# Where the cross queries' remainder stands: behind the first maximum of the next self half instead of at the end of the cross half

## The chip, the cores and the metric

The kernel runs on one core of a Trainium2 chip. The time is the device time of the core in microseconds (us), median of several runs; lower is better. TensorE does the matmuls, VectorE, ScalarE and GpSimd the work around them, and SP (SyncE) issues most of the DMA transfers.

## The reference

A decoder block over 64 sequences of 128 tokens with 128 features, in float32: self attention, cross attention over a context of 77 tokens, and a mixture of 8 experts with 2 chosen for each token.

```python
x = x + self_attention(layernorm(x))            # 16 heads of 8, softmax, Wff, bff
x = x + cross_attention(layernorm(x), ctx)      # q = h @ Wq.T + bq; k, v from ctx; mask; Wo, bo
x = x + experts(layernorm(x))                   # top 2 of 8, gelu(h @ W1 + b1) @ W2 + b2
```

The change concerns `q` of the cross attention alone.

## The kernel before

Four sequences form a block, so there are 16 blocks (`NB`), and one block has 512 query columns (`T`). Every engine runs a program written out by hand: `steps` calls `body(t, par)` for t = -3 to 17. Each call has a *self half* (VectorE and TensorE form the maxima of the self scores of block t+1, while ScalarE and TensorE run the self attention of block t) and a *cross half* (maxima of the cross scores of block t-1, cross attention of block t-2). In each half a loop over `u` goes through 19 steps; step u does one of 16 units, that is, four heads of one sequence, and then calls `in_x(u)` (self half) or `in_y(u)` (cross half), where the small work of other stages is hung in by hand. The order in each engine's queue is the order of this code; engines wait for one another on semaphores.

The scores take bf16 operands. So that they keep float32 accuracy, queries and keys are split in three bf16 parts. For the cross queries of block t this goes as follows:

- TensorE, cross half, step 16: `product("cq", t, ...)` multiplies into the PSUM bank `wb[1]` (L1579).
- ScalarE, step 17: `first("cq", t, bq_c)` writes the first part, bf16 (L828).
- VectorE, step 18: `remainder("cq", t, bq_c)` subtracts it from the bank and writes the rest to `rest["cq"]`, which is the same tile as `rest["q"]` (L1089). It signals `drained["cq"]`, which frees the bank `wb[1]`. Ahead of it stands a wait for `part3["q"]` of block t+2, the last reader of that tile.
- ScalarE, behind its whole cross half: `second("cq", t)` waits for `drained["cq"]` and writes the second part (L839).
- GpSimd, last in its body: `third("cq", t)` writes the third part (L622).
- SP, last in its body: `dump("cq", t)` writes the parts to DRAM (L392); early in the next body `stack_cross` reads them back in the layout that the scores want, with twelve transfers for keys and queries (L424). They are needed in the next cross half.

The next self half begins right behind this. VectorE's `maxima` takes `tensor_reduce` of unit 0 (L1099) and then calls `in_x(0)`, which is `divide("c", t-3, 0)`: a reciprocal (L1110) and a product (L1112) on the first half of the transposed output of an older cross block. Unit 1 and `divide("c", t-3, 1)` follow. TensorE's queue has: scores of unit 0 (L1602); the transposes `outputs_T("c", t-3, 0)` into `wb[0]` (L1662); scores of unit 1 and shifted scores of unit 0 (L1613); `outputs_T("c", t-3, 1)` into `wb[1]`, which `claim` lets start only when the bank's last user is drained; scores of unit 2, which wait for the first maximum, and so on. ScalarE's `attend` takes the exponential of unit 0 (L857) in step 1. The maxima themselves are later turned into a row and put under the stacked cross queries by three small transfers on ScalarE's queue (`fold`, L835).

Which self half follows which cross half is counted below by the iteration t: the seam from iteration t to t+1 carries the remainder of block t.

Of the kernel before, what the change touches and what calls it, by code (L numbers as in the profile page):

```python
# [35 lines left out]
NB = B // NS  # L36
# [65 lines left out]
def program(nc, x, ctx_in, mask, Wq, Wk, Wv, Wff, bff, xWq, xbq, xWk, xbk, xWv, xbv, xWo, xbo,  # L102
            Wp, WpT, sim, temp, W12, out):
    ctx = ExitStack()
    with ctx:
        place_of = {}

        def sb(name, shape, dt=F32):
            tile = ctx.enter_context(nc.sbuf_tensor(name, shape, dt))
            place_of[name] = nc.sbuf_base - prod(shape[1:]) * (2 if dt == BF16 else 4)  # L110
            return tile
# [4 lines left out]
        def sem(name, per=1):  # L116
            return Steps(ctx.enter_context(nc.semaphore(name)), per)
# [24 lines left out]
        bq_c, bk_c = sb("bq_c", [128, 1]), sb("bk_c", [128, 1])  # L142
# [130 lines left out]
        part3 = {n: sem(f"{n}_part3") for n in part1}  # L273
# [73 lines left out]
        def gate_of(t):  # L347
            return LAST_GATE if t == NB + 1 else GATE
# [12 lines left out]
        def on_(b):  # L361

            return not isinstance(b, int) or 0 <= b < NB
# [8 lines left out]
        def wait_block(engine, s, b, k=None):  # L372

            if on_(b):
                engine.wait_ge(s.sem, s.val(b, k))
# [5 lines left out]
        with nc.Block() as block:  # L381
# [430 lines left out]
            def _(act):  # L812
# [55 lines left out]

                def body(t, par):
                    def in_x(u):  # L870
                        if 2 <= u < 2 + NS and on_(t + 2):
                            normalise("1", t + 2, xin, u - 2)
                        if u == 4 and on_(t - 3):
                            evac(onT["c"][:], "onT_c", t - 3, 1)
                        if u == 5 and t >= NB and on_(t - 2):
                            evac(parts["cm"][:], "cm", t - 2, 0, rows=3 * H)
                        if u == (5 if t < NB else 7) and on_(t - 1):
                            if t == 1:
                                act.wait_ge(preset["cv"].sem, 4)
                            act.wait_ge(filled["cv"].sem, filled["cv"].val(t - 1))  # L880
                            nc.scalar.activation(in_pair(cvaug[1 - par])[0:SC, :, :, 0:DH],
                                                 wb[0][0:SC, :].rearrange("p (q g i) -> p q g i", g=NG, i=DH),
                                                 ACT.Copy).then_inc(drained["cv"].sem, 1)
                        if u == 7 and t < NB and on_(t - 2):
                            evac(parts["cm"][:], "cm", t - 2, 0, rows=3 * H)
                        if u == (8 if t < NB else 6) and on_(t - 2):
                            fold(t - 2, cqs[par])
                        if u == 8 and on_(t + 2):
                            evac(xnT["1"][:], "x1T", t + 2, 0)
                        if u == 9 and on_(t):  # L890
                            evac(cT[:], "cT", t, 1, TC)
                        if u == 10 and on_(t + 2):
                            first("q", t + 2)
                        if u == 11 and on_(t):
                            wait_block(act, dumped["ck"], t - 1)
                            first("ck", t, bk_c)
                        if u == 12 and on_(t + 2):
                            second("q", t + 2)
                        if u == 13 and on_(t + 2):
                            first("k", t + 2)  # L900
                        if u == 13 and on_(t):
                            second("ck", t)

                    def in_y(u):
                        if 0 <= u < 0 + NS and on_(t - 3) and t <= NB:
                            norm3(t - 3, u)
                        if u == 4 and on_(t):
                            evac(onT["s"][:], "onT_s", t, 1)
                        if u == gate_of(t)["turned"] and on_(t - 3):
                            turned(t - 3)  # L910
                        if u == 7 and on_(t + 1):
                            evac(parts["m"][:], "m", t + 1, 0, rows=3 * H)
                        if u in gate_of(t)["squares"] and on_(t - 3):
                            squares(t - 3, gate_of(t)["squares"].index(u))
                        if 10 <= u < 10 + NS and on_(t):
                            normalise("2", t, x2, u - 10)
                        if u == 13 and on_(t + 2):
                            if t + 2 == 0:
                                act.wait_ge(preset["v"].sem, 4)
                            act.wait_ge(filled["v"].sem, filled["v"].val(t + 2))  # L920
                            nc.scalar.activation(in_pair(vaug[par])[:, :, :, 0:DH],
                                                 wb[0][:].rearrange("p (q g i) -> p q g i", g=NG, i=DH),
                                                 ACT.Copy).then_inc(drained["v"].sem, 1)
                        if u == gate_of(t)["odds"] and on_(t - 3):
                            odds(t - 3)
                        if u == 15 and on_(t):
                            evac(xnT["2"][:], "x2T", t, 1)
                        if u == 17 and on_(t):
                            first("cq", t, bq_c)
                        if t in OPENED and u == OPENED[t][1] + 1:  # L930
                            high(OPENED[t][0])
                            if t == NB + 1:
                                split_w(LATE)

                    attend("s", t, 128, float(D) ** -0.5, in_x)
                    if t in BURSTS:
                        burst(*BURSTS[t])
                    attend("c", t - 2, SC, float(DH) ** -0.5, in_y)
                    if on_(t):
                        second("cq", t)  # L940
                    if t in BURSTS or t + 1 in BURSTS:
                        if t <= NB:
                            split_w(OPENED[t][0])
# [113 lines left out]
            def _(dve):  # L1057
# [58 lines left out]
                def add_residual(n, b, res, dst):  # L1116
# [6 lines left out]
                                            op=ALU.add).then_inc(drained[k].sem, 1)  # L1123
                    dve.wait_ge(drained[k].sem, drained[k].val(b))

                def choose(b):

                    dve.wait_ge(drained["pj0"].sem, drained["pj0"].val(b))
# [72 lines left out]

                def body(t, par):
                    def in_x(u):
                        if u < NO and on_(t - 3):
                            divide("c", t - 3, u)
                        if u in MASKS and on_(t - 1):
# [16 lines left out]
                    def in_y(u):  # L1223
# [15 lines left out]
                            weigh(t - 3)  # L1239
                        if u == gate_of(t)["route"] and on_(t - 3):  # L1240
                            route(t - 3)
                        if u == 18 and on_(t):
                            wait_block(dve, part3["q"], t + 2)
                            remainder("cq", t, bq_c)
                        if t - 3 == EARLY_BLOCKS - 1 and u == 17:
                            early_table(0)
                        if t - 3 == EARLY_BLOCKS and u < 10:
# [723 lines left out]
```

## Time and profile before

| | |
|---|---|
| median of 3 runs | 1115.98 us (1113.12, 1122.9, 1115.98) |
| profiled execution | 1114.53 us |
| its span | 1112.8 us, 30403 instructions |
| mean granted TensorE clock | 0.952 of full speed |
| busy: PE, PEld, DVE, ACT, POOL | 900.6, 660.6, 792.4, 795.2, 633.9 us |

PE is TensorE's matmuls, PEld its weight loads, DVE VectorE, ACT ScalarE, POOL GpSimd. The profiled execution takes 1.7 us around its span. The sixteen blocks with attention lie between about 100 and 740 us; the experts follow. A row names line, engine, operation, tiles written and read, and shape; in square brackets stands how long the engine was idle ahead of it and what ended that.

### The profile page before, as it was taken

To read this page: it belongs to the slowest core of one execution; us is meant where nothing else is said; L and a number is where in the kernel's file an instruction comes from. 1 tells how busy PE (TensorE), PEld (TensorE's weight loads), DVE (VectorE), ACT (ScalarE), POOL (GpSimd) and SP (SyncE) were. 2 spreads that over 40 slices of the span, in tenths; PEclk is the share of its full clock that TensorE was granted. 3 is DMA by queue.
4 is the path that set the end of the run, shared out by engine and by line. 5 is a ranking of instruction groups with operands and counts; after the bars stand their busy time and mean duration, and the time that the engine had idled before them with its cause. 6 is when DMAs were issued, how large, how long until landed. Compare 5 with 4: busy or idle time off the path is not lost.

```text
span 1112.8 us, 30403 instructions
## 1 busy us (share of the span) xinstructions
PE 900.6 (81%) x11109; PEld 660.6 (59%) x11109; DVE 792.4 (71%) x2163; ACT 795.2 (71%) x1652; POOL 633.9 (57%) x823
## 2 busy tenths in 40 slices
PE   2445878889999999889899888878889999999900
PEld 1233546666666666666566566656566778888700
DVE  2744656777887887877877877576468988888816
ACT  2124547778778878778878777777778999999900
POOL 2424233456776776666766754556467656676650
PEclk9998869999999999999999999999999999999955
DMA  3245786767677667677677672743324766665329
GB/s 87 48 128 115 151 132 139 157 115 162 142 140 157 144 141 155 144 124 157 135 147 160 142 131 66 174 86 94 93 76 141 207 196 196 201 195 176 100 85 368
DMA packets 107565, 158.82 MB, mean 143 GB/s; under 512 B 16766, under 2 KB 81937, under 8 KB 102809
## 3 DMA queue, kind: packets, MB, share of 16 engines
q1 hardware_dynamic: 94536, 134.28, 52.9%
q0 software_dynamic: 9168, 17.21, 5.2%
q10 hardware_dynamic: 3712, 5.38, 1.3%
q8 instruction: 89, 1.46, 0.6%
q14 instruction: 60, 0.48, 0.2%
HBM read 103.12 MB, written 53.78 MB: 141 GB/s over the span
## 4 chain that ended last, share of the span: by engine, by line
PE 49%; DVE 17%; issue 8%; DMA 7%; ACT 7%; POOL 7%; SPq 3%; ACTq 1%; POOLq 0%; DVEq 0%
PE pv L1627 8%; PE sc_m L1602 6%; PE wb L1579 5%; PE wb L1585 4%; PE wb L1574 4%; PE sc_a L1613 4%; DVE negm_m L1099 2%; PE pv L1856 2%; PE pv L1849 2%; PE pv L1850 2%; DVE on L1112 2%; DMA big<-y_d 2%; DVE negm_cm L1099 2%; DMA cbig<-parts_m 2%; ACT probs L857 1%
## 5 line engine op out<-in xcount | busy, mean ns | idle before, releaser
L857 ACT ACTIVATE probs<-sc_a 77x512 f32<-77x512 f32 (+1 forms) x512 | 302.1, 597 | 102.5 <-PE sc_a L1613 96.9
L643 POOL DMA_INDIRECT y_d<-yo,row x156 | 166.2, 1065 | 84.4 <-issue 37.0
L1099 DVE TENSOR_REDUCE negm_m<-sc_m 128x4 f32<-128x512 f32 x256 | 170.9, 683 | 48.4 <-PE sc_m L1602 45.7
L634 POOL DMA_INDIRECT xs_d<-xrow,slot_i x128 | 138.6, 1083 | 103.7 <-PE sc_a L1613 65.2
L1099 DVE TENSOR_REDUCE negm_cm<-sc_m 128x4 f32<-128x308 f32 x256 | 116.3, 471 | 77.6 <-PE sc_m L1602 76.2
L1627 PE MATMUL pv<-probs,big 128*32 128x128 f32 x4096 | 169.3, 285 | 2.5 <-issue 2.2
L1602 PE MATMUL sc_m<-qkbig 48*128 48x128 bf16 x1024 | 102.4, 232 | 51.1 <-DVE negm_m L1099 18.3
L1307 DVE TENSOR_TENSOR gl<-g,gh 128x512 fp32r<-128x512 f32 x156 | 107.0, 688 | 36.6 <-ACT g L1002 36.6
L1602 PEld LDWEIGHTS sc_m<-qkbig 48*128 48x128 bf16 x1024 | 60.2, 100 | 118.7 <-issue 59.6
L1627 PEld LDWEIGHTS pv<-probs,big 128*32 128x32 f32 x4096 | 99.0, 111 | 38.8 <-ACT probs L857 11.0
L1613 PE MATMUL sc_a<-qkbig 51*128 51x128 bf16 x1024 | 102.1, 226 | 8.0 <-ACT probs L857 7.8
L1613 PE MATMUL sc_a<-cbig 128*77 128x128 bf16 x1024 | 101.5, 224 | 1.9 <-ACT probs L857 1.5
L1602 PE MATMUL sc_m<-cbig 125*128 125x77 bf16 x1024 | 79.7, 201 | 14.7 <-DVE negm_cm L1099 8.4
L1602 PEld LDWEIGHTS sc_m<-cbig 125*128 125x128 bf16 x1024 | 60.2, 99 | 31.7 <-DVE negm_cm L1099 19.0
L1613 PEld LDWEIGHTS sc_a<-cbig 128*77 128x77 bf16 x1024 | 70.0, 119 | 4.8 <-ACT probs L857 3.7
L1856 PE MATMUL pv<-gl,vh 128*128 128x512 f32 x156 | 65.7, 421 | 3.8 <-DVE gl L1307 3.6
L1613 PEld LDWEIGHTS sc_a<-qkbig 51*128 51x128 bf16 x1024 | 59.6, 97 | 13.5 <-ACT probs L857 12.5
L622 POOL TENSOR_TENSOR parts_q<-rest_q,parts_q 128x512 bf16<-128x512 f32 x16 | 25.1, 1566 | 73.8 <-ACT parts_q L839 73.8
L1849 PE MATMUL pv<-gh,vh 128*128 128x512 f32 x156 | 61.9, 397 | 1.5 <-ACT gh L1002 1.4
L590 POOL TENSOR_SCALAR lnve<-lnmv 128x4 f32<-128x4 f32 x48 | 13.7, 284 | 86.0 <-DVE lnmv L1078 84.1
L1850 PE MATMUL pv<-gh,vl 128*128 128x512 f32 x156 | 61.3, 393 | 0.0
L1002 ACT ACTIVATE gh<-sc_m,bias 128x512 fp32r<-128x512 f32 x78 | 54.2, 695 | 9.0 <-issue 5.8
(214 smaller groups left out, 2296.2 us busy)
## 6 DMA issues: line engine op xcount, KB each, us to landing
wraw<-W_dram SPq DMA_DIRECT2D x39, 516.0 KB, 4.5
xg<-xs_d SPq DMA_DIRECT2D x39, 260.0 KB, 2.7
stk_q<-parts_q SPq DMA_DIRECT2D x16, 384.0 KB, 2.5
stk_k<-parts_k SPq DMA_DIRECT2D x16, 384.0 KB, 2.7
qkbig<-stk_q SPq DMA_DIRECT2D x32, 192.0 KB
qkbig<-stk_k SPq DMA_DIRECT2D x32, 192.0 KB
stk_cq<-parts_cq SPq DMA_DIRECT2D x16, 384.0 KB, 2.7
cbig<-stk_cq SPq DMA_DIRECT2D x32, 192.0 KB
```

What stands on the lines that cost most here:

```text
L634: nc.gpsimd.indirect_dma_start(out=xs_d, in_=xrow[b % 2][:, c // 2, c % 2, :], in_offset=None, out_offset=bass.IndirectOffsetOnAxis(ap=slo ...
L643: nc.gpsimd.indirect_dma_start(out=y12_d, in_=yo[i % NY][:, c, :], in_offset=None, bounds_check=2 * B * S - 1, oob_is_err=False, out_offse ...
L857: nc.scalar.activation(probs[e % 4][0:rows], sc_a[e % 2][0:rows], ACT.Exp, scale=scale)\
L1099: nc.vector.tensor_reduce(out=negm[n][:, s, HG * g + 4 * half:HG * g + 4 * half + 4], in_=sc_m[u % 2][:, 0:4 * cols].rearrange("p (j k) -> ...
L1307: nc.vector.tensor_tensor(out=gl[c], in0=g[c], in1=hi32(gh[c]), op=ALU.subtract).then_inc(gl_ok.sem, 1)
L1579: nc.tensor.matmul(wb[BANK[n]][:, 0:cols], lhsT, rhs, start=True, stop=True).then_inc(filled[n].sem, 1)
L1602: i = nc.tensor.matmul(sc_m[u % 2][:, j * cols:(j + 1) * cols], qst[rows, slot + j, s * S:(s + 1) * S], kst[rows, slot + j, s * cols:(s + ...
L1613: i = nc.tensor.matmul(sc_a[u % 2][0:cols, j * S:(j + 1) * S], kst[rows, slot + j, s * cols:(s + 1) * cols], qst[rows, slot + j, s * S:(s ...
L1627: i = nc.tensor.matmul(pv[s // 2][VW * c:VW * (c + 1), slot * S:(slot + 1) * S], va[:, HG * s + 4 * half + c, g, :], probs[u % 4][:, c * S ...
L1849: nc.tensor.matmul(o, vh[par][:, w], gh[c], start=(c == 0), stop=False)
L1850: nc.tensor.matmul(o, vl[par][:, w], gh[c], start=False, stop=False)
L1856: nc.tensor.matmul(y_banks[par][:], vh[par][:, c * 128:(c + 1) * 128], gl[c], start=False, stop=(c == FC - 1)).then_inc(w2_done.sem, 1)
```

## The change

The remainder of block t moves from step 18 of the cross half to the next self half, behind its first maximum and ahead of the first division; ScalarE's second part moves from behind the cross half to step 1 of the next self half, behind the first exponential. Both hold for blocks 0 to 14; block 15 keeps the old places. Nothing is added or left out.

```diff
 # ScalarE
                     def in_x(u):
+                        if u == 1 and on_(t - 1) and t < NB:
+                            second("cq", t - 1)
...
                     attend("c", t - 2, SC, float(DH) ** -0.5, in_y)
-                    if on_(t):
+                    if t == NB - 1:
                         second("cq", t)
 # VectorE
+                def last_queries(b):
+
+                    wait_block(dve, part3["q"], b + 2)
+                    remainder("cq", b, bq_c)
...
                     def in_x(u):
+                        if u == 0 and on_(t - 1) and t < NB:
+                            last_queries(t - 1)
                         if u < NO and on_(t - 3):
                             divide("c", t - 3, u)
...
-                        if u == 18 and on_(t):
-                            wait_block(dve, part3["q"], t + 2)
-                            remainder("cq", t, bq_c)
+                        if u == 18 and t == NB - 1:
+                            last_queries(t)
```

## Rows read from the trace of the kernel before

**Rows 1.** The page, part 4: shares of the chain that ended last, by engine.

```profile
PE 49%; DVE 17%; issue 8%; DMA 7%; ACT 7%; POOL 7%; SPq 3%; ACTq 1%; POOLq 0%; DVEq 0%
```

**Rows 2.** Groups by line: busy us, mean ns; idle before, releaser.

```profile
L1089 DVE SCALAR_TENSOR_TENSOR rest_q<-wb,bq_c,parts_cq 128x512 f32<-128x512 f32 x16 | 12.0, 751 | 26.6 <-ACT parts_cq L828 26.6
```

**Rows 3.** Chain that ended last, seam at 403 us: start, us, what.

```profile
402.89 0.70 ACT parts_cq L828
...
403.69 0.75 DVE rest_q L1089
404.44 0.60 DVE negm_m L1099
...
405.76 0.60 DVE negm_m L1099
...
406.65 0.44 DVE on L1112
```

**Rows 4.** Timeline of the same seam, all engines: start, us, instruction.

```profile
403.36 0.39 PE L1602 MATMUL sc_m<-qkbig 48*128 48x128 bf16 x4
403.69 0.75 DVE L1089 SCALAR_TENSOR_TENSOR rest_q<-wb,bq_c,parts_cq 128x512 f32<-128x512 f32 x1 [0.89 <-ACT parts_cq L828]
404.47 0.22 PE L1613 MATMUL sc_a<-qkbig 51*128 51x128 bf16 x1
404.47 0.63 ACT L839 ACTIVATE parts_cq<-rest_q 128x512 bf16<-128x512 f32 x1 [0.38 <-DVE rest_q L1089]
404.61 0.66 PE L1662 MATMUL wb<-ident,oT 128*128 128x128 f32 x4
405.01 1.28 ACT L857 ACTIVATE probs<-sc_a 128x512 f32<-128x512 f32 x2
405.18 1.15 POOL L622 TENSOR_TENSOR parts_cq<-rest_q,parts_cq 128x512 bf16<-128x512 f32 x1 [0.37 <-ACT parts_cq L839]
...
406.41 0.23 PE L1602 MATMUL sc_m<-qkbig 48*128 48x128 bf16 x1 [0.80 <-DVE negm_m L1099]
...
424.59 0.31 PE L1602 MATMUL sc_m<-cbig 125*128 125x77 bf16 x4
```

**Rows 5.** Timeline of TensorE and VectorE at the first of the two late seams.

```profile
530.74 0.38 PE L1602 MATMUL sc_m<-qkbig 48*128 48x128 bf16 x4 [0.19 <-issue]
530.80 0.75 DVE L1089 SCALAR_TENSOR_TENSOR rest_q<-wb,bq_c,parts_cq 128x512 f32<-128x512 f32 x1 [0.91 <-ACT parts_cq L828]
```

**Rows 6.** Timeline of VectorE and TensorE at the odd seams and cross halves.

```profile
113.44 3.47 DVE L1099 TENSOR_REDUCE negm_m<-sc_m 128x4 f32<-128x512 f32 x5 [4.46 <-PE sc_m L1602]
152.71 3.48 DVE L1099 TENSOR_REDUCE negm_m<-sc_m 128x4 f32<-128x512 f32 x5 [2.46 <-PE sc_m L1602]
173.86 0.30 PE L1602 MATMUL sc_m<-cbig 125*128 125x77 bf16 x4 [1.09 <-DMA cbig<-parts_m]
715.46 0.30 PE L1602 MATMUL sc_m<-cbig 125*128 125x77 bf16 x4 [1.44 <-DMA cbig<-parts_m]
```

**Rows 7.** Timeline of SP's queue: the dumps of blocks 0 and 1.

```profile
110.90 0.39 SPq L392 DMA_DIRECT2D stk_cq<-parts_cq  x1
152.18 0.38 SPq L392 DMA_DIRECT2D stk_cq<-parts_cq  x1
```

**Rows 8.** Windows: length, busy us by engine (PE, PEld, DVE, ACT, POOL), PEclk, DMA share, GB/s.

```profile
126.00:134.00 8.00, 7.59 (x133) 4.88 (x132) 6.43 (x12) 6.59 (x13) 4.56 (x6) 1.00 0.39 93
168.00:174.00 6.00, 4.50 (x91) 2.53 (x83) 3.92 (x7) 4.89 (x10) 4.36 (x6) 1.00 0.60 127
422.00:423.00 1.00, 0.59 (x12) 0.35 (x11) 1.00 (x3) 1.00 (x3) 1.00 (x2) 1.00 0.06 9
```

**Rows 9.** Chain that ended last: the row of maxima of iteration 2.

```profile
163.74 9.92 DMA cbig<-parts_m
```

**Rows 10.** Windows of iterations 7 and 8, columns as in rows 8.

```profile
402.89:444.44 41.55, 37.92 (x620) 27.27 (x624) 32.64 (x99) 33.55 (x77) 28.12 (x41) 1.00 0.70 145
444.44:488.80 44.36, 38.84 (x620) 28.00 (x623) 32.69 (x99) 33.65 (x77) 29.45 (x41) 0.96 0.70 140
```

## The prediction, made before the changed kernel was run

> **What bounds the kernel now.** I read the views from the whole to the seam. The chain of work that ended last is half TensorE, and its next share is VectorE [rows 1]: over the sixteen blocks each block runs a self half and a cross half in which the engines hand work to one another, and none is busy all the time. So a change at the seam between a cross half and the next self half counts only if it moves the chain there. The groups by line show what the change is about: VectorE's remainder of the cross queries stands idle for 26.6 us in 16 instances, always for ScalarE's first part of them [rows 2]. 7.3 us of that lie in the first instance, which has nothing to do behind it, so a later one waits some 1.3 us.
>
> The chain at one seam (block iteration 7 to 8) shows that the wait is on the path: product, first part (0.70 us), remainder (0.75), first maximum (0.60 until the next can start), first division, second maximum, second division, and only then TensorE again [rows 3]. The reader is to see that from 403.69 to 407.09 VectorE has no gap: remainder, two maxima, two divisions. What sets the end of this stretch is when VectorE can begin, and how much it has to do.
>
> **The change at a steady seam.** It takes nothing away. On VectorE it changes the order of two instructions, remainder (0.75) and first maximum (0.60): 1.35 from the start of the first to the start of the division [rows 3], and I take the same for the other order. On ScalarE the second part (0.63) goes behind the first exponential. So the question is only: could the first maximum start earlier than the remainder does now? Its scores come from TensorE, which issues them behind the product and the last value matmuls. They start at 403.36 and take 0.39, so they end at 403.75 [rows 4]. The remainder starts at 403.69. With the handover of 0.10 that the chain shows between ScalarE's end (402.89 + 0.70 = 403.59) and VectorE's start (403.69) [rows 3], the first maximum could start at 403.85: **0.16 us after** the remainder does now. The idle of VectorE ahead of the seam (0.89 us here) isn't filled, since both candidates for it hang on the same product. In the twelve seams of this kind (iterations 2 to 13) the scores end 0.06 or 0.07 after the remainder's start in nine, 0.13 in one, and 0.32 and 0.29 in the two late ones (one of each kind stands in [rows 4, 5]). The twelve add up to 1.35, so the sum is 1.35 + 12 x 0.10 = **2.5 us later**; without the handover 1.35.
>
> What is behind the reordered pair. The remainder frees the PSUM bank into which TensorE transposes the second half of the last cross output. That transpose stands in TensorE's queue ahead of the third scores. Now it starts at 404.61; in the changed kernel the remainder ends at 403.85 + 0.60 + 0.75 = 405.20, so the transpose starts near 405.3, 0.7 later, and takes 0.66 [rows 4]. The second division needs it only after the second maximum, at 405.76 + 0.60 + 0.16 = 406.52 [rows 3], so it is there half a microsecond early. TensorE's third scores, right behind the transpose, move by the same 0.7, but the fourth wait for the second maximum anyway: TensorE stands idle for 0.80 us there now [rows 4], and this cover holds the 0.7. If it were gone, the cost would be up to 0.7 per seam.
>
> ScalarE. The first exponential can start when its own scores end, at 404.47 + 0.22 = 404.69 plus a handover, some 0.25 earlier than now (405.01); the second part then follows, just when the remainder ends; the second exponential moves from 405.65 to about 406.45, behind the later transpose [rows 4]. From the third exponential on ScalarE waits for scores that VectorE's maxima let through, so I cost the delay at nothing; if that cover were gone it would be up to 0.6 per seam.
>
> GpSimd and the queues. GpSimd's third part, the dump of the three parts to DRAM on the SP queue, and the twelve stack-in transfers behind it move by about 0.9 us (second part 404.47 to 405.4). GpSimd waits for VectorE later in each self half, so its shares of the cross maxima, the residual and the row copies absorb this. The DMA engines have drained by 422 (share 0.06) and the next cross half needs the stacks at 424.59 [rows 4, 8]: 2.6 us of slack. Cost nothing.
>
> **The change at the odd seams.** In iterations 0 to 1 and 1 to 2 the next scores come late, because their operands are still in transit: the first maximum starts at 113.44 and 152.71, in both cases several microseconds after the remainder now [rows 6]. There the old order fills an idle stretch and the new one doesn't. VectorE then has five maxima back to back (3.47 us); the remainder goes into that run and costs 3.47 / 5 = **0.7 us** each. More can come by the queues: third part and dump move from 110.90 and 152.18 [rows 7] to behind the first maximum: 113.44 + 0.60 + 0.75 = 114.79, then 0.63 and 1.15 on ScalarE and GpSimd [rows 4] and a handover of 0.05 to 0.1 behind each, 116.75 and in the same way 156.0, so 5.9 and 3.9 us later, and SP's stack-in transfers with them. The first shift meets DMA engines with 8 x 0.61 = 4.9 us free between 126 and 134 [rows 8], so all but about 1 us is hidden, and the next seam waits for another transfer anyhow: I take 1.2 for this seam, bounds 0 and 5.9. The second shift meets 6 x 0.40 = 2.4 us free [rows 8], and at its end TensorE already waits 1.09 us for the row of maxima of the cross half [rows 6], a transfer of 9.92 us that ScalarE's queue issues while the stacks run [rows 9]. I take 2.0, nearer the shift less the free time (3.9 - 2.4 = 1.5) than its whole; bounds 0.7 and 3.9.
>
> By the Trainium skill (DMA: Bandwidth & Descriptors, section Issuing engines are not separate DMA queues) transfers started by ScalarE, SP and GpSimd run on the same 16 engines and interleave, whichever queue issued them. By that rule the row of maxima can't overtake the later stacks, which speaks for the upper ends, and the sum below would be about 7 us higher. The trace agrees as far as it goes: 9.92 us for three small transfers [rows 9].
>
> In iteration 14 to 15 there is no maximum to put first; VectorE's order stays. Only ScalarE's second part moves, by about 0.5, and the cross half after it waits 1.44 us for such a row too [rows 6]: 0.3 us, bounds 0 and 0.6. The last block keeps the old place.
>
> **The sum.** 2.5 + 1.2 + 2.0 + 0.3 = **6.0 us later**. The profiled execution took 1114.53 us, so the changed kernel would take 1120.5 in it; the median of the three runs lies 1.45 above the profiled one, which gives 1122. I forecast **1121 us**, between the two, 0.5% more. For this kernel 1% (11 us) is about what a measurement can tell from no change; the three runs alone lie 10 us apart. So: no change that can be measured, on the slow side. Its own range is 1114 to 1126: bounds of the odd seams, and one stretch of TensorE at 1.2 GHz more or fewer. Such a stretch lies in iteration 8, which took 44.36 us at a mean clock of 0.96 where iteration 7 took 41.55 at 1.00 [rows 10], 2.8 us.
>
> **The rivals.**
> (a) *Faster: the early maximum counts.* If the path ran from the first maximum through the third scores instead of through VectorE's whole queue, the maximum that starts 0.59 earlier (404.44 in the chain, 403.85 then) would give 12 x 0.59 = 7.1 us, or ScalarE's earlier first exponential 12 x 0.25 = 3.0; with little cost at the odd seams about **1109**. Against it: the chain goes through both divisions [rows 3], and the third scores sit behind the transpose that now waits longer. Chance 0.13.
> (b) *Slower: the bank.* The transpose that waits for the remainder holds TensorE's queue 0.7 us per seam. It decides if the 0.80 us of idle behind it isn't free, for example because the second exponential (0.6 to 0.8 late) holds the values that follow. 12 x 0.7 = 8.4 on top of the odd seams' 3.5: **1127**. Chance 0.11.
> (c) *Slower: the queues of the odd seams.* The whole shifts count: 2.5 + 5.9 + 3.9 + 0.6 = 12.9, **1128**. For it: TensorE waits for exactly these transfers there. Against: the free DMA time. Chance 0.10. The rule cited above is its mechanism.
> (d) *Much slower: the clock.* The 0.80 us of idle at the seam becomes two pieces, one ahead of the transpose and one ahead of the fourth scores. If the clock fell at every steady seam as it did in iteration 8, that is 12 x 2.8 = 34 us on top: about **1155**. Against it: the idle in sum doesn't grow, and TensorE's clock stood at 1.00 through iteration 7 with it [rows 10]. Chance 0.05. The Trainium skill (TensorE: Matmul & The Clock Gate, section A second HAM failure mode: psum-queue depth-cycling) says that short idles between groups of matmuls, from cycling through PSUM banks, can make the clock go back and forth; no row of this seam shows it.
>
> **How the numbers follow.** The forecast has 0.61. Faster by over 1% (under 1104.8) would need more than all of (a): 0.02. Slower by over 1% (over 1127.1) takes (d), most of (c), half of (b) and a little of the forecast's own tail: 0.18. The rest, 0.80, is within 1%. The range takes in the forecast, (a) in its greater part, (b) and (c), and leaves out (d) and the far end of (a): 1111 to 1128.
>
> **What would show it.** In the changed profile the remainder should start about 0.6 after the first maximum, the first maximum about 0.15 later than the remainder did relative to the product's end, and the first division 0.1 to 0.2 later; VectorE's idle for ScalarE's first part should be near zero, and as much idle for TensorE's scores should stand in its place. The steady iterations should take 41.2 to 41.8 us as now. TensorE's transpose should show a wait for the remainder, and its idle for the second maximum should shrink by as much. At the odd seams the five maxima should be broken by the remainder, and the dumps should come 5.9 and 3.9 us later. I am wrong if the steady iterations get shorter (then the scores came sooner than the rows say, or something else set the pace), or longer by more than 0.5 (bank or clock), or if the early iterations grow by over 5 us.

## The result, and the profile after

The changed kernel took **1131.28 us** (median of 10 runs, 1127.57 to 1143.34) where the kernel before took 1116.6 in its ten (1113.12 to 1126.74). The ratio is 1.0127 [1.0086, 1.0168], so it is slower by 1.3%, some 14 us. The forecast was 1121, the range ended at 1128. The profiled execution took 1128.25 us (span 1126.5, mean granted clock 0.939 where before had 0.952), 13.7 more than the profiled one before.

I cut the time between 107 and 748 us into stretches, each from ScalarE's first part of one block to that of the next. They are numbered by the block whose first part begins them, as in [rows 10]: stretch 7 begins with the seam from iteration 7 to 8. Windows of the kernel before, columns as in [rows 8], for stretches 0, 1, 3, 4, 6 and 14 (8 stands in [rows 10]), and three pieces of stretch 0:

```profile
107.43:148.71 41.28, 29.55 (x380) 19.46 (x380) 26.06 (x61) 20.05 (x40) 14.14 (x20) 0.79 0.77 144
148.71:193.47 44.76, 36.94 (x564) 26.53 (x568) 26.35 (x61) 29.32 (x58) 15.14 (x24) 0.83 0.75 138
...
238.09:279.20 41.11, 37.61 (x620) 27.07 (x622) 32.63 (x99) 33.54 (x76) 26.69 (x40) 1.00 0.68 146
279.20:320.33 41.13, 37.62 (x620) 27.09 (x624) 32.77 (x99) 33.55 (x76) 28.15 (x41) 1.00 0.72 147
...
361.76:402.89 41.13, 37.64 (x620) 27.08 (x623) 32.61 (x99) 33.54 (x76) 28.32 (x41) 1.00 0.68 148
...
695.97:734.90 38.93, 33.32 (x534) 24.51 (x533) 21.71 (x74) 28.93 (x66) 22.05 (x30) 1.00 0.55 131
...
110.00:116.00 6.00, 2.65 (x36) 1.83 (x36) 2.46 (x4) 1.71 (x4) 3.20 (x3) 0.50 0.85 195
126.00:131.00 5.00, 4.65 (x77) 2.49 (x76) 4.60 (x8) 4.90 (x11) 1.73 (x2) 1.00 0.39 69
131.00:137.00 6.00, 4.60 (x74) 3.67 (x75) 4.61 (x12) 2.29 (x5) 3.43 (x7) 1.00 0.63 202
```

The same windows of the changed kernel, with stretch 8:

```profile
107.54:152.62 45.08, 30.51 (x380) 21.31 (x380) 26.43 (x61) 19.97 (x41) 14.55 (x20) 0.75 0.71 133
152.62:199.46 46.84, 36.23 (x564) 26.33 (x568) 26.38 (x61) 29.21 (x59) 15.62 (x24) 0.89 0.68 127
...
243.75:285.08 41.33, 37.68 (x620) 27.08 (x622) 32.76 (x99) 33.43 (x76) 26.27 (x40) 1.00 0.71 145
285.08:327.93 42.85, 39.15 (x620) 28.18 (x623) 32.75 (x99) 33.49 (x76) 28.21 (x41) 0.96 0.71 140
...
369.62:410.86 41.24, 37.70 (x620) 27.08 (x623) 32.70 (x99) 33.43 (x76) 28.11 (x41) 1.00 0.70 147
...
452.99:496.06 43.07, 38.96 (x620) 28.11 (x622) 32.70 (x99) 33.53 (x76) 28.48 (x41) 0.96 0.68 142
...
706.49:747.91 41.42, 36.54 (x534) 27.04 (x534) 22.76 (x74) 29.10 (x67) 22.43 (x30) 0.88 0.51 123
...
110.00:116.00 6.00, 4.25 (x54) 2.90 (x55) 4.52 (x7) 3.83 (x8) 2.53 (x3) 0.50 0.13 37
126.00:131.00 5.00, 4.56 (x94) 2.49 (x86) 4.12 (x8) 4.50 (x10) 3.24 (x4) 1.00 0.84 118
131.00:137.00 6.00, 0.01 (x1) 0.04 (x2) 0.00 (x0) 0.60 (x1) 1.90 (x5) 0.68 0.91 179
```

By stretches, the fifteen grew from 627.47 us in sum to 640.37, by 12.9. Stretch 0 gave 3.80 of it and stretch 1 2.08, together **5.9**. In the six steady stretches that ran at a clock of 1.00 in both kernels (3, 5, 6, 7, 9, 11; 3 and 6 are shown) the growth is 1.26 in sum, 0.21 each, which makes 2.5 for twelve; nearly half of the 1.26 is stretch 7 alone (0.58), the others lie between -0.02 and 0.26. The rest is stretch 14 with 2.5, where the clock was 0.88 after and 1.00 before, and stretches in which TensorE's granted clock had a mean of 0.95 to 0.97, so that it ran at 1.2 GHz for a while: 4, 10 and 12 in the changed kernel alone, 2 before alone, 8 and 13 in both.

**A steady seam after.** Timeline of the changed kernel, seam from iteration 7 to 8, columns as in [rows 4]:

```profile
410.86 0.69 ACT L828 ACTIVATE parts_cq<-wb,bq_c 128x512 bf16<-128x512 f32 x1 [0.79 <-PE wb L1587]
411.33 0.39 PE L1610 MATMUL sc_m<-qkbig 48*128 48x128 bf16 x4
411.76 0.69 DVE L1101 TENSOR_REDUCE negm_m<-sc_m 128x4 f32<-128x512 f32 x1 [1.03 <-PE sc_m L1610]
412.37 0.74 DVE L1091 SCALAR_TENSOR_TENSOR rest_q<-wb,bq_c,parts_cq 128x512 f32<-128x512 f32 x1
413.17 0.66 PE L1670 MATMUL wb<-ident,oT 128*128 128x128 f32 x4 [0.52 <-DVE rest_q L1091]
414.49 0.23 PE L1610 MATMUL sc_m<-qkbig 48*128 48x128 bf16 x1 [0.33 <-DVE negm_m L1101]
```

The scores still come 0.47 us behind the start of the first part, and VectorE begins 0.90 behind it where it began 0.80 behind it before [rows 3, 4]. The remainder follows 0.61 later. TensorE's transpose now waits 0.52 for it, and the idle of 0.80 ahead of the fourth scores [rows 4] has become 0.33. Those scores start 3.63 behind the first part; before it was 406.41 - 402.89 = 3.52. The seam is 0.11 later. In ten of the twelve steady seams this shift is 0.10 to 0.12, in the other two 0.27 (iteration 10 to 11) and 0.48 (13 to 14), 1.9 us in sum. In these two the first scores come 0.64 and 0.85 behind the first part. Before, scores that came as late as 0.73 (10 to 11) left the fourth at 3.52, since the remainder filled the time: the old order hides late scores and the new one passes them on. The groups by line say the same for all seams (busy, mean ns, idle ahead):

```profile
L1101 DVE TENSOR_REDUCE negm_m<-sc_m 128x4 f32<-128x512 f32 x256 | 171.1, 683 | 72.6 <-PE sc_m L1610 68.9
L1091 DVE SCALAR_TENSOR_TENSOR rest_q<-wb,bq_c,parts_cq 128x512 f32<-128x512 f32 x16 | 11.9, 744 | 1.3 <-ACT parts_cq L828 1.3
```

The wait of 26.6 us for the first part [rows 2] has gone to 1.3, and the maxima wait 68.9 us for their scores. Before, that was 45.7:

```profile
L1099 DVE TENSOR_REDUCE negm_m<-sc_m 128x4 f32<-128x512 f32 x256 | 170.9, 683 | 48.4 <-PE sc_m L1602 45.7
```

The wait changed its name and kept its length: 25.3 us less for the one, 23.2 more for the other.

**The odd seam after.** Timeline of VectorE, SP's queue and TensorE, stretches 0 and 1:

```profile
111.38 0.69 DVE L1101 TENSOR_REDUCE negm_m<-sc_m 128x4 f32<-128x512 f32 x1 [10.37 <-PE sc_m L1610]
111.98 0.74 DVE L1091 SCALAR_TENSOR_TENSOR rest_q<-wb,bq_c,parts_cq 128x512 f32<-128x512 f32 x1
112.64 2.67 DVE L1101 TENSOR_REDUCE negm_m<-sc_m 128x4 f32<-128x512 f32 x4
...
114.66 0.39 SPq L392 DMA_DIRECT2D stk_cq<-parts_cq  x1
...
121.45 2.40 SPq L424 DMA_DIRECT2D cbig<-stk_cq  x6
...
129.38 0.39 SPq L392 DMA_DIRECT2D stk_q<-parts_q  x1
...
136.99 0.42 PE L1610 MATMUL sc_m<-cbig 125*128 125x77 bf16 x4 [6.02 <-DMA cbig<-stk_cq]
...
157.65 0.38 SPq L392 DMA_DIRECT2D stk_cq<-parts_cq  x1
...
178.92 0.42 PE L1610 MATMUL sc_m<-cbig 125*128 125x77 bf16 x4 [3.96 <-DMA cbig<-parts_m]
```

The remainder does break the five maxima, as forecast. The dump leaves 7.12 us behind the start of the stretch, where it left 3.47 behind it before [rows 7]: 3.65 later. The DMA engines stand nearly idle in 110 to 116 (share 0.13, before 0.85), so 4.3 us of their time is put off. From 126 to 131, where they had been free (0.39), they are busy now (0.84) and take 2.25 us of it. But at 136.99 - 6.02 = 130.97 TensorE runs out of other work. It needs the stacked cross queries then, and waits 6.02 us for them. Meanwhile SP has issued the next block's dumps, and the share is 0.91 from 131 to 137, where it was 0.63. Before, the cross half began without such a wait (TensorE):

```profile
132.50 0.31 PE L1602 MATMUL sc_m<-cbig 125*128 125x77 bf16 x4
```

The chain that ended last runs through one of these dumps. Chain of the changed kernel, stretches 0 and 1 (start, us, what):

```profile
102.66 8.01 DMA qkbig<-parts_m
...
129.38 8.91 DMA stk_q<-parts_q
...
142.39 10.21 DMA qkbig<-stk_k
...
165.93 12.13 DMA cbig<-parts_m
```

The transfer that stands third here, in the chain before:

```profile
139.89 10.76 DMA qkbig<-stk_k
```

DMA issues between 105 and 160 us, last column the median us from issue to landing, for the dump of the self queries, before:

```profile
stk_q<-parts_q SPq DMA_DIRECT2D x1, 384.0 KB, 2.5
```

and after:

```profile
stk_q<-parts_q SPq DMA_DIRECT2D x1, 384.0 KB, 8.9
```

The late stack transfers thus hit twice: TensorE waits for them, and the dump behind them on SP's queue takes 6.4 us longer to land, which holds up the operands of the next self half (the last of them on the chain starts at 142.39 where it started at 139.89). The chain of this execution goes by the second of the two. In stretch 1 it goes by the row of maxima of the cross half, which takes 12.13 us where it took 9.92 [rows 9].

### The profile page after: what moved, and what is told of

Read it like the earlier page. It is cut to its first block, busy times and chain, and to the rows that moved or that the text cites. A ratio compares the mean times of both kernels' runs of the same rounds, so it can differ in the third digit from the quotient of the medians.

```text
span 1126.5 us, 30403 instructions
## 1 busy us (share of the span) xinstructions
PE 913.0 (81%) x11109; PEld 671.5 (60%) x11109; DVE 795.5 (71%) x2163; ACT 793.8 (70%) x1652; POOL 633.2 (56%) x823
## 4 chain that ended last, share of the span: by engine, by line
PE 51%; DVE 16%; issue 8%; DMA 8%; ACT 7%; POOL 7%; SPq 3%; ACTq 1%; POOLq 0%; DVEq 0%
PE pv L1635 8%; PE sc_m L1610 6%; PE wb L1587 5%; PE wb L1593 5%; PE sc_a L1621 4%; PE wb L1582 4%; PE pv L1864 2%; PE pv L1857 2%; PE pv L1858 2%; DVE on L1114 2%; DMA big<-y_d 2%; DMA cbig<-parts_m 2%; DVE negm_m L1101 2%; DVE negm_cm L1101 2%; ACT probs L857 2%
## 5 line engine op out<-in xcount | busy, mean ns | idle before, releaser
L1101 DVE TENSOR_REDUCE negm_m<-sc_m 128x4 f32<-128x512 f32 x256 | 171.1, 683 | 72.6 <-PE sc_m L1610 68.9
L1635 PE MATMUL pv<-probs,big 128*32 128x128 f32 x4096 | 171.7, 288 | 2.4 <-issue 2.4
L1621 PEld LDWEIGHTS sc_a<-qkbig 51*128 51x128 bf16 x1024 | 59.2, 97 | 12.9 <-ACT probs L857 12.2
```

What stands on the lines that cost most here:

```text
L1101: nc.vector.tensor_reduce(out=negm[n][:, s, HG * g + 4 * half:HG * g + 4 * half + 4], in_=sc_m[u % 2][:, 0:4 * cols].rearrange("p (j k) -> ...
L1621: i = nc.tensor.matmul(sc_a[u % 2][0:cols, j * S:(j + 1) * S], kst[rows, slot + j, s * cols:(s + 1) * cols], qst[rows, slot + j, s * S:(s ...
L1635: i = nc.tensor.matmul(pv[s // 2][VW * c:VW * (c + 1), slot * S:(slot + 1) * S], va[:, HG * s + 4 * half + c, g, :], probs[u % 4][:, c * S ...
```

## The experiments

All eleven beside the two kernels, with what the rest leans on. The dump's lateness is its issue on SP's queue less the start of the first part; lengths are from one profiled execution each. Ratios are against the kernel before in the same job (medians 1120.48 for the first four, 1121.15 for the next four, 1118.96 for the last three).

| kernel | dump of block 0, 1 after first part | stretch 0, 1 | median us | ratio |
|---|---|---|---|---|
| before | 3.47, 3.47 | 41.28, 44.76 | 1116.6 | |
| after | 7.12, 5.03 | 45.08, 46.84 | 1131.28 | 1.0127 [1.0086, 1.0168] |
| e1 new order from block 2 | 3.47, 3.46 | 39.01, 46.21 | 1125.08 | 1.0035 [1.0007, 1.0064] |
| e2 new order in blocks 0, 1 | 7.64, 3.61 | 48.03, 45.36 | 1132.29 | 1.0106 [1.0068, 1.0144] |
| e3 ScalarE's part alone | 7.75, 4.84 | 45.21, 44.47 | 1126.8 | 1.0078 [1.0049, 1.0108] |
| e4 VectorE's part alone | 8.98, 6.12 | 44.99, 46.98 | 1132.94 | 1.0138 [1.0090, 1.0185] |
| e5 new order in block 0 | 8.17, 3.47 | 47.57, 44.47 | 1126.68 | 1.0075 [1.0039, 1.0111] |
| e6 new order in block 1 | 3.47, 6.87 | 39.34, 48.19 | 1124.78 | 1.0037 [1.0006, 1.0067] |
| e7 old order, late dumps | 8.76, 6.61 | 44.90, 48.92 | 1128.79 | 1.0092 [1.0049, 1.0135] |
| e8 old order, VectorE filler | 3.47, 3.46 | 41.24, 46.46 | 1124.2 | 1.0024 [0.9997, 1.0051] |
| e9 ScalarE's part from block 2 | 3.47, 3.46 | 40.04, 43.39 | 1120.54 | 1.0007 [0.9974, 1.0040] |
| e10 e1 with early scores | 3.47, 3.46 | 40.23, 44.10 | 1115.41 | 0.9963 [0.9927, 0.9998] |
| e11 early scores, old order | 3.46, 3.46 | 38.76, 44.18 | 1116.81 | 0.9977 [0.9947, 1.0007] |

### Which blocks: e1, e2

Each place of the change is put under a set of blocks; the old places serve the others.

```diff
+ACT_NEW = range(2, NB - 1)      # e2: range(0, 2)
+DVE_NEW = range(2, NB - 1)      # e2: range(0, 2)
 # ScalarE
-                        if u == 1 and on_(t - 1) and t < NB:
+                        if u == 1 and on_(t - 1) and t - 1 in ACT_NEW:
                             second("cq", t - 1)
...
-                    if t == NB - 1:
+                    if on_(t) and t not in ACT_NEW:
                         second("cq", t)
 # VectorE
-                        if u == 0 and on_(t - 1) and t < NB:
+                        if u == 0 and on_(t - 1) and t - 1 in DVE_NEW:
                             last_queries(t - 1)
...
-                        if u == 18 and t == NB - 1:
+                        if u == 18 and on_(t) and t not in DVE_NEW:
                             last_queries(t)
```

Expected of e1: 

> The new order for blocks 2 to 14; blocks 0 and 1 keep the old places on both engines. Theory A (the queues at the start: in the first two iterations the dump and the stack-in transfers come late and run into the next ones; the rest is TensorE's clock): the first two iterations take 41.3 and 44.8 us as in the kernel before, and of the 14.7 us that the change cost about 6 are gone, so 8 to 9 above before (ratio near 1.0075). Theory B (the bank: TensorE's transpose waits for the remainder at each steady seam): 13 to 14 above before (ratio near 1.012).

Expected of e2: 

> The new order for blocks 0 and 1 alone. Theory A: 6 us above before (ratio near 1.005), all of it in the first two iterations (45.1 and 46.8 us instead of 41.3 and 44.8). Theory B: under 1.5 us above before, since these seams have no transpose that waits for the bank.

Measured: e1 is 0.35% slower (3.9 us, 0.8 to 7.2), e2 1.06% (11.9 us, 7.6 to 16.1). Both miss the sizes expected, 8 to 9 and 6. They add up to 15.8, the whole change to some 14. So by the timed runs two blocks of fifteen carry about three quarters of the loss, and the steady seams with the last one cost about what their forecast said (2.5 + 0.3). The traces place less in the two stretches: they are 5.9 us longer in the changed kernel and 7.4 in e2. The rest of e2's 11.9 isn't located; its stretches 2 to 12, which have the old order, took 468.9 us in its profiled execution and 461.7 before, with a granted clock of 0.93 to 0.96 in four of them, and of 0.96 in two before.

e1's fourth scores stand 4.3 us later than before in sum over its twelve steady seams, near the 3.9. About 3.2 of that comes from three seams (2, 10, 12) where the first scores come 1.11 to 1.63 behind the first part.

In e2 the dump of block 1 leaves on time (3.61): stretch 0 has become so long that the next self scores no longer come late. The start of e2's cross half in stretch 0 on TensorE shows the wait, and here the chain goes by the stack transfer itself:

```profile
139.72 0.42 PE L1612 MATMUL sc_m<-cbig 125*128 125x77 bf16 x4 [6.48 <-DMA cbig<-stk_cq]
```

```profile
126.33 13.29 DMA cbig<-stk_cq
```

It does so in e3 and e5 too (11.49 and 12.61 us); in e4 and e7 it goes by the dump (6.19 and 7.58), as in the changed kernel. So either hit can set the pace.

### Which engine: e3, e4

```diff
+ACT_NEW = range(NB - 1)         # e4: ()
+DVE_NEW = ()                    # e4: range(NB - 1)
```

Expected of e3: 

> ScalarE's half of the change alone: the second part behind the next half's first exponential, VectorE's remainder in its old place at the end of the cross half. Theory A: the second part of blocks 0 and 1 still waits for a late exponential, so dump and stacks are late by 5 and 3 us and most of the cost at the start is there: 4 to 6 us above before. Theory B: the bank is freed as before, so no change (within 2 us).

Expected of e4: 

> VectorE's half of the change alone: the remainder behind the first maximum, ScalarE's second part in its old place, ahead of the first exponential of the next self half, which now waits for the remainder. Theory A: the cost at the start (6 us) as in the full change, and a first exponential about 1 us later at twelve steady seams, of which part is hidden: 8 to 16 us above before. Theory B: the same bank wait as in the full change, 14 us, and the late exponential on top: 15 to 25 us above before.

Measured: either one alone loses, e3 by 8.7 us (5.5 to 12.1; 4 to 6 were expected) and e4 by 15.5 (10.1 to 20.7). In e3 VectorE keeps its order, so nothing is added to its run of maxima; still stretch 0 has 45.21 us, because the second part, and with it the dump, waits for the first exponential of the late self half (7.75 behind the first part). Its stretch 1 is no longer than before (44.47), though the second dump leaves 1.4 later. In e4 the second part waits for the late remainder (8.98). Both parts hold the dump, so undoing one of them doesn't free it.

### Each block by itself: e5, e6

```diff
+ACT_NEW = range(0, 1)           # e6: range(1, 2)
+DVE_NEW = range(0, 1)           # e6: range(1, 2)
```

Expected of e5: 

> The new order for block 0 alone. Theory A (the whole shift of the dump counts, since the stack-in transfers of the cross queries run into the dump of the next self queries): iteration 1 grows by 4 to 7 us, iteration 2 doesn't; 5 to 6 us above before (ratio near 1.005). Theory C (VectorE: the remainder in the run of five maxima is what costs): iteration 1 grows by 0.7 us; under 1 us above before.

Expected of e6: 

> The new order for block 1 alone. Theory A: iteration 1 is as before, iteration 2 grows by 2 to 5 us because TensorE waits longer for the row of cross maxima; 2 to 5 us above before. Theory C: 0.7 us.

Measured: block 0 alone costs 8.4 us (4.4 to 12.4; 5 to 6 were expected), block 1 alone 4.1 (0.7 to 7.5), together 12.5, about as e2. TensorE's waits lie in the stretch whose dump is late, in e5:

```profile
142.52 0.42 PE L1612 MATMUL sc_m<-cbig 125*128 125x77 bf16 x4 [5.48 <-DMA cbig<-stk_cq]
```

and in e6, in the next stretch:

```profile
177.13 0.42 PE L1612 MATMUL sc_m<-cbig 125*128 125x77 bf16 x4 [4.26 <-DMA cbig<-stk_cq]
```

### Transfers or VectorE: e7, e8

The new order does two things in the odd seams: the dumps come late, and VectorE gets one more instruction in its run of maxima. e7 does the first alone, on the kernel before: SP holds the dumps of blocks 0 and 1 until the fifth maximum of the next self half.

```diff
                     sp.wait_ge(part3[n].sem, part3[n].val(b))
+                    if n == "cq" and b in (0, 1):
+                        sp.wait_ge(max_ok["m"].sem, max_ok["m"].val(b + 2, 5))
```

e8 does the second alone, on the kernel before too: one more VectorE instruction behind the first maximum, whose result nobody reads.

```diff
                     def in_x(u):
+                        if u == 0 and t in (1, 2):
+                            wide = w_q[:].unsqueeze(1).broadcast_to([128, NS, 128])
+                            nc.vector.tensor_tensor(out=scrap[:, 0:NS * 128].rearrange("p (s d) -> p s d", s=NS),
+                                                    in0=wide, in1=wide, op=ALU.add)
```

Expected of e7: 

> The old order on VectorE, ScalarE and GpSimd; only SP holds the dumps of blocks 0 and 1 until the fifth maximum of the next self half is done, which is when the changed kernel issues them. Theory A: nearly all of the cost of the new order for blocks 0 and 1 (11.9 us, ratio 1.0106) is there: 8 to 12 us above before, and TensorE waits for the stacked cross queries in iteration 1. Theory C: within 1.5 us of before.

Expected of e8: 

> The old order everywhere, with one more VectorE instruction of about the remainder's length (0.7 us, an addition that nobody reads) behind the first maximum at the two seams after blocks 0 and 1. Theory A: 0.7 us for each seam at most, so within 1.5 us of before. Theory C: most of the 11.9 us.

Measured: e7, with the old order on every compute engine, loses 10.3 us (5.5 to 15.1), about as much as e2. So late transfers alone, with no compute engine's order changed, cost about the whole. Its dumps leave later than e2's, so it shows the kind of the loss rather than its exact size. Its timeline shows SP's queue and TensorE as after the change:

```profile
119.87 0.39 SPq L394 DMA_DIRECT2D stk_cq<-parts_cq  x1
...
139.79 0.42 PE L1604 MATMUL sc_m<-cbig 125*128 125x77 bf16 x4 [4.34 <-DMA cbig<-stk_cq]
```

and its dump of the self queries lands as late (DMA issues, 105 to 160 us):

```profile
stk_q<-parts_q SPq DMA_DIRECT2D x1, 384.0 KB, 7.6
```

e8 costs 2.7 us (-0.3 to 5.7; 1.5 at most was expected), though its filler took twice the 0.7 us that I meant it to take:

```profile
114.47 1.43 DVE L1206 TENSOR_TENSOR scrap<-w_q 128x512 f32<-128x512 f32 x1
```

Its stretch 0 has 41.24 us, the same as before; its stretch 1 has 46.46, 1.7 more, about as much as e1's 46.21 with the old order in that seam. So the loss in the odd seams is in the main the lateness of the transfers; a small part by VectorE isn't ruled out. The table says it once more, over all thirteen kernels: stretch 0 has 38.76 to 41.28 us (mean 40.0) in the seven whose dump leaves 3.5 us behind the first part, and 44.90 to 48.03 (mean 46.0) in the six whose dump leaves 7.1 to 9.0 behind it. Stretch 1 has a mean of 44.9 in eight and 47.1 in the five whose dump leaves 4.8 to 6.9 behind; there the two groups overlap (43.39 to 46.46, and 44.47 to 48.92).

Within the six the length doesn't follow the lateness. The clock has a share in it: e2 and e5, the longest (48.03 and 47.57), have a granted clock of 0.50 from 139 to 151 us, at and behind the end of TensorE's wait, and the other four (44.90 to 45.21) 0.70 to 0.82. Why the clock stays low in these two, no run here tells.

### The steady seams: e9, e10, e11

```diff
+ACT_NEW = range(2, NB - 1)
+DVE_NEW = ()
```

Expected of e9: 

> ScalarE's half of the change alone, and only for blocks 2 to 14. Theory A (steady seams cost a little because VectorE starts later; ScalarE's place is hidden): within 2 us of before. Rival (a) of the prediction (ScalarE's earlier first exponential counts): 3 to 4 us faster.

Measured: 0.8 us (-2.9 to 4.5). ScalarE's second part behind the first exponential costs nothing that shows; the fourth scores stand at 3.51 to 3.53 in ten of the twelve steady seams, as before.

e10 takes e1 and makes the first maximum really early: TensorE issues the scores of unit 0 of the next self half ahead of the last step's values of the cross half, in blocks 2 to 13. e11 does that with the old order.

```diff
+EARLY_SCORES = range(2, NB - 2)
-                def beside(attn, maxi, between):
+                def beside(attn, maxi, between, ahead=None):
                     for u in range(STEPS):
-                        if maxi and u < UNITS:
+                        if ahead and u == STEPS - 1:
+                            wait_block(pe, max_ok["cm"], ahead[1] - 3)
+                            for n in ("q", "k"):
+                                pe.wait_ge(stacked[n].sem, stacked[n].val(ahead[1]))
+                            scores(ahead[0], ahead[1], 0, *ahead[2:])
+                        if maxi and u < UNITS and not (u == 0 and maxi[0] == "m" and maxi[1] - 2 in EARLY_SCORES):
...
-                    beside(attn, maxi, in_y)
+                    beside(attn, maxi, in_y, ("m", t + 2, qs[par], ks[par], S) if t in EARLY_SCORES else None)
```

Expected of e10: 

> The new order for blocks 2 to 14, and TensorE issues the first scores of the next self half ahead of the last two units of values instead of behind them (blocks 2 to 13). Theory A (at a steady seam VectorE's queue sets the pace and it can't start earlier because the scores come no sooner than the first part): the first maximum starts some 0.5 us earlier and fills VectorE's idle; of the 3.9 us of the new order from block 2 on 5 to 6 come back, so 0 to 3 us faster than before. If it is the bank that costs at the steady seams: 3 to 5 us slower than before, as without the early scores.

Expected of e11: 

> The early scores of the run beside it, with the old order on VectorE and ScalarE for all blocks. Theory A: the remainder still goes first and starts no sooner, so no gain: within 2 us of before. If TensorE sets the pace at the seam: faster or slower by some 4 us (12 seams, 0.3 us of scores moved).

Measured: e10 takes 1115.41 us, 0.9963 [0.9927, 0.9998]; e11 1116.81, 0.9977 [0.9947, 1.0007]. e10 has the lowest time of all here, 4.1 us under the kernel before (0 to 3 were expected), with an interval that only just leaves out no change; the timed runs don't tell it from e11. Timeline of e10, seam from iteration 7 to 8:

```profile
400.12 0.39 PE L1613 MATMUL sc_m<-qkbig 48*128 48x128 bf16 x4
400.23 0.69 ACT L831 ACTIVATE parts_cq<-wb,bq_c 128x512 bf16<-128x512 f32 x1 [0.79 <-PE wb L1590]
...
400.55 0.69 DVE L1104 TENSOR_REDUCE negm_m<-sc_m 128x4 f32<-128x512 f32 x1 [0.43 <-PE sc_m L1613]
...
401.16 0.74 DVE L1094 SCALAR_TENSOR_TENSOR rest_q<-wb,bq_c,parts_cq 128x512 f32<-128x512 f32 x1
...
403.28 0.23 PE L1613 MATMUL sc_m<-qkbig 48*128 48x128 bf16 x1 [0.32 <-DVE negm_m L1104]
```

Now the first maximum starts 0.32 us behind the first part instead of 0.90, and the fourth scores 3.05 behind it instead of 3.63 in the changed kernel and 3.52 before: 0.47 per seam under before, 5.6 for twelve, of which 4.1 is found. In this kernel the first maximum fills the time in which VectorE would wait for the first part. The early scores by themselves (e11) give 2.6 us, no sure gain; the new order by itself (e1) loses 3.9. The seams tell e10 from e11 where the times don't: in e11 the fourth scores stand at 3.51 or 3.52 in nine of the twelve, as before, and at 3.67 to 4.39 in three; in e10 at 3.05 or 3.06 in ten, 3.19 and 3.28 in two.

## Why the prediction was wrong, point by point

**The step that failed** is the price of the odd seams, 1.2 + 2.0 = 3.2 us. It measured 5.9 in the profiled execution, 8.2 by the means of the thirteen kernels (6.0 + 2.2) and 11.9 in the timed runs of e2. By the timed runs the excess, 8.7 (4.4 to 12.9), is as large as the whole miss: the change cost some 14 us against 6.0 forecast. By the one profiled execution it is 2.7 of a miss of 7.7, and most of the rest stands in stretch 14 and in stretches with a lower clock. The mechanism was written down, as rival (c), which had the chance of 0.10: the whole shift counts. That its 9.8 for these two seams lies between the measured sizes is in part luck, as the shifts it adds up were too long; those measured, 3.65 and 1.56, make 5.2. The prediction's own sign of being wrong, early iterations longer by over 5 us, came true.

What was wrong in it is the sentence that 4.9 us of free DMA time between 126 and 134 hide "all but about 1 us". That compared work put off with free time by its amount alone. Two things were missed. First the deadline: TensorE needs the stacked queries at 131, and of the free time only 5 x 0.61 = 3.1 us lay ahead of that, against 4.3 put off. Second what comes behind on the same queue: the next dumps leave SP at 129 to 133 and were put behind the late stack transfers, landing in 8.9 us instead of 2.5. So the first shift cost at least its length, not a part of it: 5.1 us in stretch 0 for dumps that leave 4.7 later, as the mean of the four kernels without the low clock there, and 7.8 for 4.4 in e2 and e5. "The next seam waits for another transfer anyhow" was true, but that transfer is behind the late ones as well. For stretch 1, I took 2.0 of 3.9; it grew 2.1 in the profiled execution, for a shift that was only 1.6. The size came out, the shift under it didn't, so this is luck.

**The shifts themselves** were mis-sized the other way: 5.9 and 3.9 forecast, 3.65 and 1.56 behind the first part measured. In the changed kernel the first self half began sooner (first maximum at 111.38, before at 113.44 [rows 6]), since its row of maxima, in flight from 102.66, landed in 8.01 us where it took 9.38 before. That is no sure effect of the change: with the dump on time the row took 8.08 and 8.13 in e10 and e11, and with a late dump 9.25 in e7. In the seven kernels with the dump on time the first maximum starts 4.14 to 6.01 behind the first part, and the 6.01 from which I worked out the first shift is the longest of them.

The Trainium skill (DMA: Bandwidth & Descriptors, section Issuing engines are not separate DMA queues) has transfers of all issuers interleave on the same 16 engines. The row of maxima in stretch 1, 12.13 us in the changed kernel for 9.92 before, fits that, though it took 9.92 and 9.54 in e3 and e4, whose dumps are late too.

**The steady seams** went as worked out. The first maximum can start only when its scores are there, VectorE begins 0.10 later (0.16 forecast), the transpose takes a wait for the remainder (0.52), the idle ahead of the fourth scores shrinks (0.80 to 0.33), and the seam ends 0.11 later. 1.9 us by the fourth scores of the twelve seams, 12 x 0.21 = 2.5 by the stretches at full clock, 3.9 by e1 with the last seam, against 2.5 + 0.3. That 2.5 comes out to the digit is luck, since nearly half of it rests on stretch 7, which has 41.25 to 42.63 us over the thirteen kernels in either order. That both candidates for VectorE's idle time hang on TensorE's queue is shown by e10: with the scores issued earlier the same new order ends 0.7% lower than in e1 by their two ratios, and its fourth scores come 0.35 to 0.58 sooner than at ten of the changed kernel's seams. Rival (a) fails for the reason given, rival (b) isn't seen: the cover of 0.80 held the transpose's 0.52. ScalarE's move at nothing fits e9 (0.8 us, -2.9 to 4.5).

**Stretch 14** was forecast at 0.3 and grew 2.5, at a clock of 0.88. The change doesn't need that: e10 has the new place in block 14 and takes 38.98 us in this stretch at a clock of 1.00, as before (38.93), while e7, with the old order everywhere, takes 40.54 at 0.92.

**Open: the clock.** Rival (d) as put, a fall at every seam, is not seen. But the three kernels with VectorE's new order at the steady seams and the scores where they were (after, e1, e4) have four of the stretches 2 to 12 at a clock of 0.98 or less each. The eight with VectorE's old order at these seams and the scores where they were have 0 to 4 (before 2, e2 4, e3 1, e5 1, e6 0, e7 1, e8 4, e9 1); e10 has one, e11 two. The sum of these eleven stretches is 463.9 to 469.5 us in the three, mean 466.3, and 457.4 to 468.9 in the eight, mean 462.1. The difference of 4.2 is more than 11 x 0.21 = 2.3, but the groups overlap, and no run here tells whether the new order brings such stretches on. Nor does one tell where the part of e2's timed loss lies that its stretches 0 and 1 don't hold.

## What to carry to other kernels

A step that is moved takes along every transfer that hangs on it. Where a later stage waits for such a transfer, compare the shift with that stage's deadline and with what is queued behind, not with the sum of the free DMA time; where the transfers set the pace, take the whole shift as the likeliest price. Read the shift itself from more than one execution. To fill an engine's idle time, look first at who feeds the filler: if it hangs on the same queue as the work it steps ahead of, the wait only changes its name, until its producer is moved up too (e10). And leave out of a reordering the few first iterations in which the idle time lies elsewhere; here that took back most of the loss (e1), though not all.

## What the runs showed of the hardware

In stretch 0, the dump of the self queries (384 KB, SP's queue) landed in 6.2 to 9.3 us in the six kernels whose stack transfers had left late (after 8.9, e2 9.3, e3 7.2, e4 6.2, e5 8.4, e7 7.6), and in 2.5 to 3.8 in the seven others (before, e1 and e8 2.5, e6 2.6, e9 3.6, e10 3.2, e11 3.8). The Trainium skill (DMA: Bandwidth & Descriptors, section Queues, rings and completion order) says that each engine takes a ring's descriptors in order, and that the semaphore's increment lands only after every earlier write of that engine. The changed kernel fits that: the dump, issued at 129.38 behind the stack transfers, has landed at 129.38 + 8.91 = 138.29, and those transfers release TensorE 1.3 us before that, at 136.99.
